# A ring of three PSUM banks shared by transposed scores, transposes and output projection

### What does this kernel compute?

```python
xn = _layernorm(x, axis=-1)
x = x + _L0_attn_ref(xn, ...) + _L0_ffn_ref(xn, ...)

def _L0_attn_ref(x, ...):
    q = _lora_linear(x, Wq, bq, Aq, Bq)
    k = x @ Wk.T + bk
    v = _lora_linear(x, Wv, bv, Av, Bv)
    ...
    scores = jnp.einsum('bhqd,bhkd->bhqk', q, k) / np.sqrt(D).astype(np.float32)
    weights = jax.nn.softmax(scores, axis=-1)
    out = jnp.einsum('bhqk,bhkd->bhqd', weights, v)
    out = out.transpose(0, 2, 1, 3).reshape(B, T, C)
    return out @ Wo.T + bo
```

### What does the change do?

`misc` is no longer a bank of its own: `st_ps` has three banks instead of two, and `misc` is the third of them in the other stages. In attention, transposed scores and the uses of `PLAN` go round the three banks in the order in which TensorE issues them; a write waits for whatever emptied the last entry of its bank, exponential, copy or VectorE operation. Each kind of use has its own pair of semaphores. OT moves from step 3 to step 2 of a unit, NT from steps 5 and 7 to 4 and 6. The four output projections of 256 columns (steps 4 to 7 of group 1) become two of 2 x 256 columns (steps 4 and 6), and VectorE adds 128 x 512 at once. The last batch is stored in two transfers instead of four.

```diff
@@ -50,13 +50,14 @@
 
 
 PLAN = {
-    (0, 1): ["MT"], (0, 3): ["OT"], (0, 5): ["NT0"], (0, 7): ["NT1"],
-    (1, 1): ["MT"], (1, 3): ["OT"], (1, 4): ["WO0"], (1, 5): ["WO1"], (1, 6): ["WO2"], (1, 7): ["WO3"],
-    (2, 1): ["MT"], (2, 3): ["OT"],
-    (3, 1): ["MT"], (3, 3): ["OT"],
+    (0, 1): ["MT"], (0, 2): ["OT"], (0, 4): ["NT0"], (0, 6): ["NT1"],
+    (1, 1): ["MT"], (1, 2): ["OT"], (1, 4): ["WO0"], (1, 6): ["WO1"],
+    (2, 1): ["MT"], (2, 2): ["OT"],
+    (3, 1): ["MT"], (3, 2): ["OT"],
 }
-EPI = ["OT", "NT0", "NT1", "WO0", "WO1", "WO2", "WO3"]
-LAST_BATCH = {"NT0", "NT1", "WO0", "WO1", "WO2", "WO3"}
+EPI = ["OT", "NT0", "NT1", "WO0", "WO1"]
+LAST_BATCH = {"NT0", "NT1", "WO0", "WO1"}
+RING = 3
 
 
 def uses(kind, g, i):
...
@@ -73,25 +74,31 @@
     return out
 
 
-def listed(kind):
-    return [(g, n) for g in range(G) for i in range(STEPS) for n in uses(kind, g, i)]
-
-
-N_FIRST, N_MID, N_LAST = len(listed("first")), len(listed("mid")), len(listed("last"))
-
-
-def misc_before(b, kind, g, name):
-
-    if kind == "start":
-        return 0
+def ring_order(kind):
+
+    out = []
+    for g in range(G):
+        for i in range(STEPS):
+            out += [(g, 2 * i), (g, 2 * i + 1)] + [(g, name) for name in uses(kind, g, i)]
+    return out
+
+
+RING_BANK = {entry: n % RING for n, entry in enumerate(ring_order("mid"))}
+if len(RING_BANK) % RING == 1:
+    RING_BANK[ring_order("mid")[-1]] = 1
+
+
+def ring_before(kind, entry):
+
+    here = ring_order(kind)
+    for other in reversed(here[:here.index(entry)]):
+        if RING_BANK[other] == RING_BANK[entry]:
+            return other, 0
     if kind == "first":
-        return 1 + listed("first").index((g, name))
-    if kind == "mid":
-        return (b - 1) * N_MID + (1 + N_FIRST + listed("mid").index((g, name)))
-    before_last = 1 + N_FIRST + (B - 2) * N_MID
-    if kind == "last":
-        return before_last + listed("last").index((g, name))
-    return before_last + N_LAST + EPI.index(name)
+        return None, 0
+    for other in reversed(ring_order("mid")):
+        if RING_BANK[other] == RING_BANK[entry]:
+            return other, 1
 
 
 def lora_attention_moe(nc, x, wqT, wkT, wvT, woT, bq, bk, bv, bo, aq, bqT, av, bvT, rw, rb, wg, wu, wd, cst, out):
...
@@ -218,22 +225,23 @@
 
 
         s_ps = ctx.enter_context(nc.psum_tensor("s_ps", [P, 4, T], F32))
-        st_ps = ctx.enter_context(nc.psum_tensor("st_ps", [P, 2, T], F32))
+        st_ps = ctx.enter_context(nc.psum_tensor("st_ps", [P, RING, T], F32))
         o_ps = ctx.enter_context(nc.psum_tensor("o_ps", [P, T], F32))
-        misc = ctx.enter_context(nc.psum_tensor("misc", [P, T], F32))
-
-        p_ps, a_xt_ps, v_ps = s_ps[:, 0:2, :], s_ps[:, 2:4, :], st_ps
+        misc = st_ps[:, 2, :]
+
+        p_ps, a_xt_ps, v_ps = s_ps[:, 0:2, :], s_ps[:, 2:4, :], st_ps[:, 0:2, :]
         rt_ps, rk_ps = o_ps, misc
         prep_ps = [misc, o_ps, p_ps[:, 0, :], p_ps[:, 1, :]]
 
-        gu_ps, dn_ps, xt_ps, ht_ps = s_ps[:, 0:2, :], s_ps[:, 2:4, :], st_ps, [o_ps, misc]
-
-        epi_banks = {"OT": misc, "NT0": s_ps[:, 0, :], "NT1": s_ps[:, 1, :], "WO0": s_ps[:, 2, :], "WO1": s_ps[:, 3, :],
-                     "WO2": st_ps[:, 0, :], "WO3": st_ps[:, 1, :]}
-
-        def bank_of(kind, name):
-
-            return epi_banks[name] if kind == "epi" else misc
+        gu_ps, dn_ps, xt_ps, ht_ps = s_ps[:, 0:2, :], s_ps[:, 2:4, :], st_ps[:, 0:2, :], [o_ps, misc]
+
+        epi_banks = {"OT": misc, "NT0": s_ps[:, 0, :], "NT1": s_ps[:, 1, :], "WO0": s_ps[:, 2, :], "WO1": s_ps[:, 3, :]}
+
+        def bank_of(kind, g, name):
+
+            if kind == "start":
+                return misc
+            return epi_banks[name] if kind == "epi" else st_ps[:, RING_BANK[(g, name)], :]
 
 
         w_in, staged_in, whi_done, wlo_done = sems("w_in", "staged_in", "whi_done", "wlo_done")
...
@@ -368,9 +377,9 @@
                         dst = stack[row:row + src.shape[0], g, j, :].bitcast(F32).rearrange("p (h n) -> p h n", h=HP)
                         sp.dma_start(dst, src).then_inc(stack_in[g], 16)
 
-            def load_max(b, g, freed):
-
-                sp.wait_ge(misc_free, freed)
+            def load_max(b, g):
+
+                sp.wait_ge(mt_free, G * b + g + 1)
                 for r in range(2):
                     for row, src in ((64 * r + SROWS, nmax_hi), (64 * r + SROWS + 1, nmax_lo)):
                         sp.dma_start(stack[row:row + 1, g, 0, :].bitcast(F32).rearrange("p (k q) -> p k q", k=NP),
...
@@ -523,10 +532,11 @@
                     load_res(b)
 
             batches(sp, attention)
-            for t in range(TT):
-                sp.wait_ge(misc_free, misc_before(0, "epi", 0, f"WO{t}") + 1)
-                sp.dma_start(out[(B - 1) * T + P * t:(B - 1) * T + P * t + P, :], res[:, t, :]).then_inc(res_out, 16)
-            sp.wait_ge(res_out, 16 * (B - 1 + TT))
+            for n in range(2):
+                sp.wait_ge(wo_free, 2 * (B - 1) + n + 1)
+                rows = slice((B - 1) * T + 2 * P * n, (B - 1) * T + 2 * P * n + 2 * P)
+                sp.dma_start(out[rows, :].rearrange("(t p) c -> p t c", p=P), res[:, 2 * n:2 * n + 2, :]).then_inc(res_out, 16)
+            sp.wait_ge(res_out, 16 * (B - 1 + 2))
 
 
         @block.tensor
...
@@ -596,29 +606,54 @@
             projections(pe, project)
 
 
+            def ring_turn(b, kind, entry):
+
+                other, back = ring_before(kind, entry)
+                if other is None:
+                    return
+                g, name = other
+                u = G * b + (g - G * back)
+                if name == "MT":
+                    pe.wait_ge(mt_free, u + 2)
+                elif name == "OT":
+                    pe.wait_ge(ot_free, u)
+                elif name in ("NT0", "NT1"):
+                    pe.wait_ge(nt_free, 2 * b + (int(name[2]) - 1 - 2 * back))
+                elif name in ("WO0", "WO1"):
+                    pe.wait_ge(wo_free, 2 * b + (int(name[2]) - 1 - 2 * back))
+                else:
+                    wait_if(pe, exp_done, NS * G * b + (NS * (g - G * back) + name + 1))
+
             def use(b, kind, g, name):
-                bank = bank_of(kind, name)
-
-                after = {"NT1": "NT0", "WO1": "WO0", "WO2": "WO0", "WO3": "WO0"}.get(name, name) if kind == "epi" else name
-                wait_if(pe, misc_free, misc_before(b, kind, g, after))
+                bank = bank_of(kind, g, name)
+                if kind not in ("start", "epi"):
+                    ring_turn(b, kind, (g, name))
                 if name == "MT":
                     u1, par = (0, 0) if kind == "start" else (G * b + g + 1, (g + 1) % 2)
                     pe.wait_ge(max_done, NP * (u1 + 1))
-                    last = pe.transpose(bank[0:NS, 0:P], nmax[:, par, :, :].rearrange("p r k -> p (r k)"), ident)
+                    pe.transpose(bank[0:NS, 0:P], nmax[:, par, :, :].rearrange("p r k -> p (r k)"), ident).then_inc(mt_full, 1)
                 elif name == "OT":
                     w = UNITS - 1 if kind == "epi" else G * b + g - 1
                     pe.wait_ge(osb_ready, w + 1)
                     for t in range(TT):
                         last = pe.transpose(bank[:, P * t:P * t + P], o_sb[:, P * t:P * t + P], ident)
+                    last.then_inc(ot_full, 1)
                 elif name in ("NT0", "NT1"):
                     k = int(name[2])
+                    if k == 0:
+                        pe.wait_ge(ot_free, UNITS if kind == "epi" else G * b)
                     for t in range(TT):
                         last = pe.transpose(bank[:, P * t:P * t + P], on[:, t, P * k:P * k + P], ident)
+                    last.then_inc(nt_full, 1)
                 else:
-                    t = int(name[2])
-                    for k in range(CC):
-                        last = pe.matmul(bank[:, 0:C], onT[:, k, P * t:P * t + P], wo_s[:, k, :], start=(k == 0), stop=(k == CC - 1))
-                last.then_inc(misc_full, 1)
+                    n = int(name[2])
+                    if n == 0:
+                        pe.wait_ge(nt_free, 2 * B if kind == "epi" else 2 * b)
+                    for t in (2 * n, 2 * n + 1):
+                        for k in range(CC):
+                            last = pe.matmul(bank[:, C * (t % 2):C * (t % 2) + C], onT[:, k, P * t:P * t + P], wo_s[:, k, :],
+                                             start=(k == 0), stop=(k == CC - 1))
+                    last.then_inc(wo_full, 1)
 
             def score_pair(v, g, k):
 
...
@@ -709,12 +744,12 @@
             slot_tiles(pe, expert_step)
 
 
-            def score_t(u, g, n):
+            def score_t(b, kind, g, n):
 
                 t, j, r = n // HG, n % HG // 2, n % 2
                 rows = slice(64 * r, 64 * r + TROWS)
-                wait_if(pe, exp_done, NS * u + (n - 1))
-                pe.matmul(st_ps[:, r, :], stack[rows, g, 1, T * j + P * t:T * j + P * t + P],
+                ring_turn(b, kind, (g, n))
```

(49 more changed lines are left out.)

### What does the profiler show before the change?

One profiled execution on the slowest core, in us unless ns is written; L12 is line 12 of the kernel. 1 busy time (PEld: TensorE's weight loads), 2 busy tenths in 40 slices (PEclk: granted clock), 3 DMA queues, 4 the chain that ended last, 5 costly groups with the idle time before them and its releaser, 6 DMA issues.

```text
span 881.9 us, 18655 instructions
## 1 busy us (share of the span) xinstructions
PE 785.2 (89%) x5074; PEld 444.6 (50%) x5075; DVE 604.8 (69%) x1257; ACT 424.1 (48%) x865; POOL 256.4 (29%) x311
## 2 busy tenths in 40 slices
PE   3867677674799999996799999999999999999997
PEld 2644444451688888885333443433434334343343
DVE  5655545447477777774688888788887878878841
ACT  0222222220233333332257767677676776767764
POOL 4354444333000000000035305308053170531713
PEclk9988888886799999999569999999999999999999
DMA  5377777676333333336353524445335453454310
GB/s 185 110 229 215 222 219 202 199 204 207 94 102 101 103 101 105 101 101 138 90 104 81 144 63 98 117 111 129 76 97 119 110 134 70 97 122 106 85 50 24
DMA packets 86200, 109.43 MB, mean 124 GB/s; under 512 B 12276, under 2 KB 61462, under 8 KB 86166
## 3 DMA queue, kind: packets, MB, share of 16 engines
q1 hardware_dynamic: 79446, 91.71, 38.1%
q0 software_dynamic: 6144, 16.79, 7.7%
q10 hardware_dynamic: 576, 0.52, 0.2%
HBM read 63.36 MB, written 45.09 MB: 123 GB/s over the span
## 4 chain that ended last, share of the span: by engine, by line
PE 71%; DMA 15%; DVE 5%; SPq 5%; ACT 2%; issue 2%; POOL 0%; ACTq 0%; POOLq 0%; DVEq 0%
PE st_ps L717 18%; PE s_ps L673 17%; PE o_ps L729 16%; DMA qk_scr<-qk_lo 14%; PE s_ps L629 7%; PE misc L620 3%; PE misc L612 2%; PE st_ps L657 2%; SPq L354 2%; SPq L369 2%; DVE qk_lo L916 1%; ACT qk_hi L799 1%; DVE work L910 1%; PE misc L616 1%; PE o_ps L688 1%
## 5 line engine op out<-in xcount | busy, mean ns | idle before, releaser
L1089 DVE TENSOR_REDUCE nmax<-s_ps 128x2 f32<-128x1024 f32 x256 | 311.5, 1223 | 64.3 <-PE s_ps L629 63.7
L868 ACT ACTIVATE probs<-st_ps 128x512 f32<-128x512 f32 x512 | 278.0, 595 | 137.1 <-PE st_ps L717 124.6
L717 PE MATMUL st_ps<-stack 50*128 50x512 f32 x512 | 182.7, 509 | 1.6 <-DMA stack<-nmax_lo 0.8
L729 PE MATMUL o_ps<-probs,v_aug 128*32 128x256 f32 x2048 | 167.8, 400 | 0.4
L629 PE MATMUL s_ps<-stack 48*128 48x512 f32 x512 | 137.4, 447 | 8.6 <-issue 5.4
L717 PEld LDWEIGHTS st_ps<-stack 50*128 50x128 f32 x512 | 69.3, 188 | 120.6 <-ACT probs L868 93.0
L1186 POOL COPY v_aug<-v_st 128x256 f32<-128x256 f32 x32 | 12.6, 400 | 344.4 <-DMA v_st<-v_scr 211.0
L673 PE MATMUL s_ps<-wgu_hi,qk_hi 128*128 x288 | 104.2, 402 | 0.7 <-DVE qk_hi L1099 0.7
L729 PEld LDWEIGHTS o_ps<-probs,v_aug 128*32 128x32 f32 x2048 | 41.0, 109 | 94.0 <-issue 64.5
L827 ACT ACTIVATE work<-s_ps 128x256 f32<-128x256 f32 x72 | 27.6, 384 | 118.7 <-PE s_ps L673 118.7
L1163 POOL DMA_INDIRECT xg_scr<-work,pos_b x64 | 66.0, 1032 | 64.0 <-DVE pos_b L959 45.9
(11 more groups left out here) (150 smaller groups left out, 1030.6 us busy)
## 6 DMA issues: line engine op xcount, KB each, us to landing
stack<-qk_scr SPq DMA_DIRECT2D x128, 128.0 KB, 3.0
work<-xg_scr SPq DMA_DIRECT2D x72, 128.0 KB, 2.1
yg_scr<-work SPq DMA_DIRECT2D x72, 128.0 KB, 1.7
work<-in_x SPq DMA_DIRECT2D x16, 512.0 KB, 4.1
qk_scr<-qk_hi SPq DMA_DIRECT2D x32, 256.0 KB
qk_scr<-qk_lo SPq DMA_DIRECT2D x32, 256.0 KB
stack<-qk_scr SPq DMA_DIRECT2D x128, 64.0 KB, 3.1
v_scr<-work SPq DMA_DIRECT2D x8, 512.0 KB
```

Of the source, the lines that this page charges most:

```text
L717: pe.matmul(st_ps[:, r, :], stack[rows, g, 1, T * j + P * t:T * j + P * t + P], stack[rows, g, 0, T * j:T * j + T], start=True, stop=True) ...
L729: last = pe.matmul(o_ps[32 * j:32 * j + 32, n:n + T // 2], v_aug[:, g, t, j, :], probs[:, t % 2, T * j + n:T * j + n + T // 2], start=(t = ...
L868: act.activation(probs[:, t % 2, T * j:T * j + T], st_ps[:, n % 2, :], ACT.Exp, scale=float(D) ** -0.5).then_inc(exp_done, 1)
L1089: dve.tensor_reduce(nmax[:, g % 2, :, k], s_ps[:, h:h + 2, :], X, ALU.max, negate=True).then_inc(max_done, 1)
```

### How long did it take before?

| | |
|---|---|
| time, median of 3 runs | 888.29 us (887.39 to 895.51) |
| the profiled execution | 884.07 us, span 881.9 us |
| granted TensorE clock, mean over the span | 0.936 |
| TensorE busy | 785.2 us (89%) |
| VectorE busy | 604.8 us (69%) |
| ScalarE busy | 424.1 us (48%) |
| GpSimd busy | 256.4 us (29%) |
| from 600 to 650 us | TensorE 50.00, VectorE 40.23, ScalarE 34.61 us, granted clock 1.00 |

### What happened to the run time?

New time over old: 0.9505, so faster.

The kernel after takes 846.8 us (median of 4 runs, 842.3 to 855.92) against 887.84 us before; the ratio is 0.9505, 95% interval 0.9438 to 0.9572. The prediction of 854 us (843 to 870) holds, but it made the gain too small: 34 us against 41 us.

The account below looks back on a forecast made before the run. The prediction took attention to be held by a two-bank handshake between TensorE and ScalarE, not a full engine. It counted on 60% of 54 us, 32 us, plus about 2 us: 34 us off 888 us, 854 us, range 843 to 870.

Parts of the forecast that it names:

- partly a wait: Attention, TensorE: a pair of transposed scores takes 0.43 us with banks free, 0.84 us in a plain step, waiting for ScalarE.
- the prediction's count of places: Attention: 18 plain steps of a batch's 32 each wait 0.41 us, at most 7.4 us a batch, 54 us over 7.3 batches.
- The share won back: Attention: 60% of the 54 us stall counted on as gain, 32 us.
- the near limit: Attention: VectorE's maximum, 1.23 us a step plus bank drains, becomes the near limit beside a stall-free step of 1.23 us.
- Ring slots held by VectorE: Attention, rival: scores behind VectorE-held slots wait 0.4 us more, 12 a batch, 35 us, 923 us; slower by over 1%: 0.03.
- every transpose cover the stall behind it: Attention before: 14 steps a batch carry a transpose or projection, whose TensorE time (0.59 us for four transposes) covers the wait.
- Moved steps and wider projections: Attention: transposes cost TensorE what they did, output projection's adds become two instead of four; no gain in us given.
- 2 us for the last two units: End of attention, where no plain scores run: about 2 us more gained.
- The 7.3 batches: Attention: number of batches running in this form, taking 7.4 us a batch to 54 us.

### Why the prediction came out right, and its gain too small

The main cause is the third bank for the transposed scores. With two banks, TensorE waited for ScalarE's exponential to leave the bank, 6.86 us in every batch of 55 us; with three it waits 1.32 us. The difference of 5.54 us is nearly all of the 5.69 us by which the batch got shorter, 54.96 to 49.27 us. (Two wide projections in place of four give 0.40 us more; against that, pairs of 0.44 to 0.47 us, which these sums leave out, add some 0.2 us.) With all of the change kept but the scores back on two banks the kernel took 884.66 us (ratio to before 0.998, interval 0.9953 to 1.0007); with the ring alone, the steps, projections and stores as before, it took 848.21 us (0.958, 0.9539 to 0.9621).

- **The bottleneck.** The prediction read TensorE's nearly full busy time as partly a wait, from pairs of transposed scores of 0.43 and 0.84 us. That was right. Shortening each exponential in the kernel before from 0.60 to 0.38 us, with two banks left, took the batch to 49.08 us and the time to 850.29 us. The busy share showed none of it: from 600 to 650 us TensorE is shown 50.00 us busy before and 49.98 us after, while it ran 391 matrix instructions before and 436 after.
- **The size of the stall: the prediction's count of places.** It had every one of the 18 plain steps of a batch, those not behind a transpose or a projection, wait 0.41 us, 7.4 us a batch and 54 us in all. The chain of one whole batch has 14 stalls, ten of 0.51 to 0.52 us and four of 0.41 to 0.44 us, 6.86 us in all. Where several plain steps follow each other only every second one stalls (0.94, 0.43, 0.94, 0.43 us in a row), probably because a stall lets ScalarE catch up. So the places were too many and the stall too small, and the sum came out 0.5 us a batch too large.
- **The share won back: the step that was mis-sized.** The prediction counted on 60%, 4.4 us a batch, as VectorE's 1.23 us a step would be the near limit and the banks that it drains would hold up the ring. The ring won back 5.54 of 6.86 us, 81%. A stall-free step of TensorE took 0.43 + 0.24 + 0.57 = 1.24 us, and VectorE kept up with it: when its maxima read half the columns and its busy time fell from 45.12 to 28.63 us of 50, the batch took 49.07 us, 0.2 us less, and the stalls stayed at 1.30 us. That VectorE catches up in the steps that carry a transpose or a projection, where TensorE needs 0.21 to 1.92 us more, fits the 17.7 us in 372 us that it idled for the projections, but was not tested by itself. The two misses pull opposite ways: 60% of the measured stall would have been 30 us, further from the outcome than the 32 us predicted, so part of its closeness is luck.
- **Ring slots held by VectorE.** This was the rival: scores behind a bank that VectorE empties wait 0.4 us more, 12 times a batch, 923 us. In the steady batches it did not come about: over 372 us the scores' weight loads waited 11.5 us for the operation that empties the outputs' transpose, and the scores' pieces on the chain behind those waits are 0.43 and 0.44 us. In the first unit of attention it did, once: a score had the bank of the transpose of the maxima just before it, and TensorE stood idle 0.48 us until VectorE had emptied it.
- **The stall that stays, 1.32 us a batch.** The prediction had every transpose cover the stall behind it by its own time on TensorE. The four transposes of a unit's output, 0.59 us together, do; the transpose of the maxima takes 0.21 us and does not, and the pair behind it takes 0.61 to 0.64 us in place of 0.43 us, four times a batch, 0.81 us. The other 0.51 us is the last pair of a batch, 0.94 us, whose second score has the bank of the score two before it, because 76 turns do not divide by three. With four projections of the old width a batch has 78 turns, and that pair takes 0.45 us. The prediction had no term for this.
- **Moved steps and wider projections.** The prediction gave them nothing of its own, and the runs agree: all of the change without the third bank for scores shortens the batch by 0.64 us and the total time not measurably, and the ring without them is as fast as with them, in part because it is also without the stalled last pair. On the chain, the projections of a batch fell from four of 1.06 us to two of 1.92 us, 0.40 us.
- **The end and the start.** The prediction added 2 us for the last two units. From their first to their last pair of transposed scores it took 21.34 us before (847.49 to 868.83 us) and 18.92 us after (811.75 to 830.67 us), 2.4 us less, so this term was right. The 7.3 batches were too many: 7.3 x 5.69 + 2.4 = 43.9 us, while attention got 37.8 us shorter in the traces (456.7 to 418.9 us). The rest is missing at attention's start. There the granted clock was 0.50, a pair took 0.72 us in both kernels, so that there was no such stall to win back, and the low clock lasted longer after the change.

The rule of the Trainium skill, Perfetto Trace Analysis, section Matmuls, that independent matmul groups should rotate through PSUM banks so that emptying one overlaps the next group's matmuls, agrees with this trace: two banks were already a rotation, and the third one was worth some 5.5 us of a 55 us batch. The same page of the Trainium skill, section Optimization Strategy, takes the same gap repeating on the busiest engine as a possible sign of too few buffers. Here the repetition was there, 0.94 and 0.43 us in turn on the chain of waits, while the engine's busy time had no gap.

### What carries over to other kernels?

Where a producer writes two PSUM buffers and the consumer's time for one is close to half of the producer's step, compare like pieces on the chain of waits, not busy shares: a pair that takes 0.43 us once and 0.94 us the next time is waiting for a bank. A bank that rare uses keep to themselves can join the ring of the frequent ones, even if a third engine empties those uses, as long as they add time of their own to the producer's step. Such a use takes a turn: one that is shorter than the stall leaves the rest of it behind (0.21 us here), and turns that do not divide by the number of banks cost a stall where the round closes. Before discounting a gain for the next limit, count over a whole batch: the next engine needs only to keep up on average.

### What did the runs show of the hardware that was not expected?

At the start of attention TensorE's granted clock was 0.50 (1.2 GHz) in every profiled run, and how long it stayed there differed. In the kernel after, TensorE had idled 10.7 us behind VectorE at the end of the experts, ahead of it, and then waited three times, 0.9 us in all, for maxima in the first steps. The rows of 455 to 460 us, before and then after:

```profile
455.00:460.00 5.00, 5.00 (x40) 2.06 (x32) 3.91 (x5) 2.64 (x6) 3.78 (x5) 0.88 1.07 168
```

```profile
455.00:460.00 5.00, 5.00 (x32) 2.11 (x28) 3.41 (x5) 2.00 (x4) 3.79 (x4) 0.50 1.09 221
```

In the kernel before, the clock was back at 1.00 from 460 us on, in the kernel after only from 470 us on. A plain step at the low level, from the chain of waits of the kernel after:

```profile
459.47 1.01 PE o_ps L764 x8
460.48 0.72 PE st_ps L752 x2
461.21 0.43 PE s_ps L664
```

That is 2.16 us in place of 1.24 us, so ten more microseconds at that level cost some 4 us (10 / 2.16 = 4.6 steps of 0.92 us more each). This is an estimate. The stretch up to where GpSimd starts the same operation of the same batch (538.27 us before, 534.79 us after) holds more than a batch of attention and gained only 3.5 us, less than one steady batch; that cost is part of what is missing. With the scores back on two banks the clock was back at 1.00 from 460 us on, with the ring but the old steps and projections from 475 us on, and with the ring and maxima over half the columns, where attention began 7.6 us later, from 480 us on. With exponentials of half the width in the kernel before, it was at 1.00 from 460 us, fell to 0.50 again from 470 us, behind a stretch (465 to 470 us) in which TensorE was busy 3.34 of 5 us, and was at 1.00 from 480 us on.

One thing sets the three kernels with the ring apart. In the first unit a score has the bank of the transpose of the maxima just before it, and TensorE stood idle until VectorE had emptied it: 0.5 us in the kernel after, 1.1 us in the other two. In those two the granted clock had already risen to 0.92 and 1.00; TensorE was busy 3.41 of 5 us in that stretch (the rest of its idle time was for maxima), and the clock was at 0.50 or 0.51 in the next. The three kernels without the ring have no such wait. This points to the ring's order in the first unit, but no run removes that wait alone, and with one trace for each kernel it stays open.
